# A chunked linear attention with a 4-bit feed-forward: norm offsets made by ScalarE, and the decayed high parts of seven chunks made head by head from the values

## The chip, the cores and the metric

The kernel runs on all 8 cores of one Trainium2 chip. Each core runs the same program on its own data and no core waits for another. The time is the device time of the slowest core, in microseconds (us), as the median of several executions.

## What is computed

A transformer block on x of 2 x 2048 x 512 in float32: a layer norm, a linear attention with 16 heads (4 key and value heads, 128 wide) whose state decays with the distance, an output projection and a residual, then a second layer norm and a feed-forward with 4-bit weights and a low-rank addition. The part that the change touches is the norm and the state:

```python
def _layernorm(x, axis=-1, eps=1e-05):
    m = jnp.mean(x, axis=axis, keepdims=True)
    v = jnp.var(x, axis=axis, keepdims=True)
    return (x - m) / jnp.sqrt(v + eps)
...
def step(kv, inp):
    qi, ki, vi = inp
    scores = jnp.einsum('bhid,bhjd->bhij', qi, ki) * diag[None]
    o_intra = jnp.einsum('bhij,bhje->bhie', scores, vi)
    o_inter = jnp.einsum('bhid,bhde->bhie', qi * q_dec[None, :, :, None], kv)
    kv = blk[None, :, None, None] * kv + jnp.einsum('bhjd,bhje->bhde', ki * k_dec[None, :, :, None], vi)
    return (kv, o_intra + o_inter)
```

The norm is applied as x times rstd plus an offset, where the offset is minus the mean times rstd. The state is a sum over tokens of keys times values, with a decay for each token and head. The kernel puts the decay on the values.

## The kernel before

Each core owns 512 tokens of one sequence (chunks 12 to 15 of a window of 16 chunks of 128 tokens) and computes keys, values and the state over the whole window, so chunks 0 to 11 are a prefix that gives only the state. Every float32 product is made of three TensorE passes: each operand is split into a high part (a rounded copy) and a low part (the full value minus the high part). ScalarE (ACT) makes most high parts and VectorE (DVE) or GpSimd (POOL) the low parts.

Each engine has its program written out by hand, in order, and waits on semaphores. For chunk n of the prefix the steps are:

- DVE `statistics` and `norm_scale` make mean, variance, rstd (`ln_rstd`) and the offset (`ln_nmr`), with ACT `root` in between; for LN_ON_POOL, the groups of chunks 6 and 7 and of 8 and 9, POOL makes them. ACT `normalize(n)` applies them in one pass with two per-partition operands.
- TensorE (PE) transposes x (`transpose_x`, bank_tr), ACT `high_of_transposed` and DVE `low_of_transposed` split it, PE makes `keys(n)` (bank_k; chunk 1 in bank_st) and `values(n)` (bank_v).
- DVE `rotate_keys` writes two products, POOL `add_keys` adds them, ACT `high_keys` and DVE `low_keys` split the sum.
- ACT `copy_values` copies the values to `v_tok`. POOL `decay_values(n, i)` multiplies them by `k_decay`, one column for each head, in three units i: key head 2 with four heads, key head 3 with four heads, and key heads 0 and 1 with the heads whose decay isn't all zero. ACT `high_decayed(n, i)` copies that full product to a high part (one instruction a unit), DVE `low_decayed(n, i)` subtracts. PE `state_sums(n)` multiplies keys and decayed values into the banks bank_st.

There is one buffer for units 0 and 1 and one for unit 2, so chunk n's products wait for chunk n-1's `state_sums`. The live heads of key heads 0 and 1 are 1 in chunks 0 and 1, 2 in chunks 2 to 4, 3 in chunks 5 and 6, and 4 in chunk 7.

PE's order in step n is `keys(n)`, `transpose_x(n + 1)`, `values(n)`, `state_sums(n - 1)`. ACT's is `high_decayed(n - 1, 0..2)`, sometimes `root`, `high_of_transposed` of x of n + 1, `copy_values(n)`, `high_keys(n)`, `normalize(n + 2)`, and in steps 7 to 10 a `high_weight` of one of the first four query pieces, whose low parts POOL makes in the same steps. DVE's is `low_decayed(n - 1, 0)` and (n - 1, 1), `rotate_keys(n)`, `low_decayed(n - 1, 2)`, `low_of_transposed` of x of n + 1, norm work, `low_keys(n)`. After the prefix come the own chunks, 16 queries and attention tasks, the output projection with the second norm, and the feed-forward. The first four query pieces lie in SBUF long before step 4, since their loads stand behind the first x loads on SP's queue. The queue of loads is the same in both kernels.

Of the kernel before, what the change touches and what calls it, by code (L numbers as in the profile page):

```python
# [1283 lines left out]

# [448 lines left out]
```

## Time and profile before

| | us |
|---|---|
| median of 3 executions | 365.89 (365.51 to 378.52) |
| the profiled execution | 366.58 |
| its span on the slowest core (core 6) | 364.8 |
| spans of the 8 cores | 362.0 to 364.8 |
| busy: PE, weight load, DVE | 353.1, 296.7, 282.2 |
| busy: POOL, ACT | 254.5, 188.5 |

The granted TensorE clock is 0.999 to 1.000 on every core. Busy time of an engine is an average over stages with different limits, and PE's own busy time is modelled, so stalls are read from the starts of its matmuls. The slowest core is the one shown everywhere below.

### The profile page before, as it was taken

The numbers are of one execution on the slowest core, as the hardware profiler recorded it, in microseconds if no ns is written. First come the engines' busy times: TensorE is split into PE (matmuls) and PEld (weight loads), VectorE is DVE, ScalarE is ACT, GpSimd is POOL, SyncE is SP. The second block draws the span as 40 slices with busy tenths as digits, with TensorE's granted clock in tenths as the row PEclk, the third lists the DMA queues.
The fourth block names the chain that finished last, engine by engine and source line by source line (L and its number), as shares of the span: only waits on it lengthen the run. The fifth ranks groups of instructions, "written<-read, shape, count | busy, mean of one in ns | idle before, by whom it ended". The sixth has DMA issues, their size and how long they took to land.

```text
span 364.8 us, 5228 instructions; the slowest of 8 cores (362.0 to 364.8 us)
## 1 busy us (share of the span) xinstructions
PE 353.1 (97%) x1744; PEld 296.7 (81%) x1744; DVE 282.2 (77%) x474; ACT 188.5 (52%) x334; POOL 254.5 (70%) x202
## 2 busy tenths in 40 slices
PE   7798999999999999999999999999999999999996
PEld 5687899777788878778888888888898888888884
DVE  4799989999989993987675556646988998889812
ACT  4456665555568766876645555454565324231310
POOL 0365888779978883975742665665278999999950
PEclk9999999999999999999999999999999999999999
DMA  6995000001000230551052312498324898777303
GB/s 154 296 306 190 1 3 0 0 3 58 2 0 0 79 124 1 169 178 63 26 144 88 115 58 86 128 199 203 108 97 140 185 244 190 186 167 180 60 1 115
DMA packets 23659, 39.61 MB, mean 109 GB/s; under 512 B 3152, under 2 KB 5968, under 8 KB 23632
## 3 DMA queue, kind: packets, MB, share of 16 engines
q1 hardware_dynamic: 23632, 39.28, 39.8%
q8 instruction: 14, 0.23, 0.3%
q14 instruction: 13, 0.11, 0.1%
HBM read 38.22 MB, written 1.05 MB: 108 GB/s over the span
## 4 chain that ended last, share of the span: by engine, by line
PE 71%; DVE 15%; issue 4%; ACT 3%; POOL 3%; DMA 2%; SPq 1%; DVEq 0%; POOLq 0%
PE bank_st L197 12%; PE bank_st L199 12%; PE bank_st L198 12%; DVE arena_r L1027 4%; PE bank_tr L737 4%; PE bank_tr L197 3%; PE bank_k L197 3%; PE bank_tr L198 3%; PE bank_tr L199 3%; PE bank_v L199 3%; PE bank_v L197 3%; PE bank_k L199 3%; PE bank_v L198 3%; PE bank_k L198 3%; DMA w_ring<-in_w_attn 2%
## 5 line engine op out<-in xcount | busy, mean ns | idle before, releaser
L1532 POOL TENSOR_TENSOR w_ring_r<-w_ring,w_ring_r 128x512 fp32r<-128x512 f32 (+1 forms) x67 | 92.5, 1395 | 38.5 <-ACT w_ring_r L1296 38.1
L1296 ACT CAST w_ring_r<-w_ring 128x512 fp32r<-128x512 f32 (+1 forms) x71 | 42.0, 607 | 39.7 <-DVE w_ring L1111 36.6
L1570 POOL TENSOR_TENSOR arena<-arena,k_decay 128x512 f32<-128x512 f32 (+3 forms) x52 | 57.9, 1141 | 5.6 <-PE bank_st L199 5.6
L1027 DVE TENSOR_TENSOR arena_r<-arena,arena_r 128x512 fp32r<-128x512 f32 (+6 forms) x42 | 44.7, 1083 | 1.4 <-ACT arena_r L1332 1.0
L1332 ACT CAST arena_r<-arena 128x512 fp32r<-128x512 f32 (+6 forms) x42 | 27.7, 672 | 15.0 <-POOL arena L1570 14.8
L1103 DVE SCALAR_TENSOR_TENSOR w_ring<-arena,w_ring 128x512 f32<-128x512 int32 x26 | 35.3, 1362 | 0.0
L1551 POOL TENSOR_TENSOR arena<-arena,rot 128x384 f32<-128x384 f32 (+1 forms) x16 | 21.7, 1358 | 18.6 <-DVE rot L1013 16.5
L197 PE MATMUL bank_st<-xt_own_r,w_ring_r 128*128 128x512 f32 (+1 forms) x96 | 34.3, 357 | 0.0
L198 PE MATMUL bank_st<-xt_own_r,w_ring_r 128*128 128x512 f32 (+1 forms) x96 | 34.0, 354 | 0.0
L199 PE MATMUL bank_st<-xt_own_r,w_ring_r 128*128 128x512 f32 (+1 forms) x96 | 33.9, 354 | 0.0
L1584 POOL TENSOR_TENSOR rot<-rot,arena 128x512 f32<-128x512 f32 x16 | 20.7, 1295 | 12.7 <-ACT rot L1350 12.6
L1082 DVE TENSOR_TENSOR bank_tr<-bank_tr,arena 128x512 f32<-128x512 f32 x16 | 11.1, 697 | 21.0 <-PE bank_tr L199 21.0
L1603 POOL TENSOR_TENSOR kt_own_r<-kt_own,kt_own_r 128x512 fp32r<-128x512 f32 x16 | 24.5, 1534 | 3.7 <-DVE kt_own_r L1122 3.6
L197 PE MATMUL bank_st<-w_ring_r,arena_r 128*128 128x512 f32 (+1 forms) x68 | 26.5, 390 | 0.3 <-DVE arena_r L987 0.3
L199 PE MATMUL bank_st<-w_ring_r,arena_r 128*128 128x512 f32 (+1 forms) x68 | 26.3, 386 | 0.0
L198 PE MATMUL bank_st<-w_ring_r,arena_r 128*128 128x512 f32 (+1 forms) x68 | 26.2, 386 | 0.0
L1590 POOL TENSOR_TENSOR states_r<-states,states_r 16x512 fp32r<-16x512 f32 x10 | 13.6, 1363 | 17.4 <-ACT states_r L1374 17.0
L1122 DVE CAST kt_own_r<-kt_own 128x512 fp32r<-128x512 f32 x16 | 14.3, 892 | 12.6 <-ACT kt_own L1400 12.6
L197 PE MATMUL bank_st<-arena_r 128*128 128x512 f32 (+3 forms) x52 | 20.6, 396 | 2.4 <-DVE arena_r L1027 1.9
L197 PEld LDWEIGHTS bank_st<-xt_own_r,w_ring_r 128*128 128x128 f32 x96 | 18.1, 189 | 2.8 <-issue 0.3
L199 PEld LDWEIGHTS bank_st<-xt_own_r,w_ring_r 128*128 128x128 f32 x96 | 18.1, 189 | 2.5
L198 PEld LDWEIGHTS bank_st<-xt_own_r,w_ring_r 128*128 128x128 f32 x96 | 18.1, 189 | 2.4
(175 smaller groups left out, 1011.5 us busy)
## 6 DMA issues: line engine op xcount, KB each, us to landing
w_ring<-in_w_attn SPq DMA_DIRECT2D x32, 256.0 KB, 4.2
arena<-in_w_ffn SPq DMA_DIRECT2D x32, 256.0 KB, 4.8
w_ring<-in_w_scale SPq DMA_DIRECT2D x64, 128.0 KB, 4.6
states<-in_lora SPq DMA_DIRECT2D x10, 256.0 KB, 4.4
arena<-in_x SPq DMA_DIRECT2D x4, 512.0 KB, 10.8
w_ring<-in_w_attn SPq DMA_DIRECT2D x8, 192.0 KB, 6.6
arena<-in_x SPq DMA_DIRECT2D x4, 256.0 KB, 6.8
x_own<-in_x SPq DMA_DIRECT2D x2, 512.0 KB, 10.0
```

What stands on the lines that cost most here:

```text
L197: pe.matmul(out, ll, rh, start=first, stop=False, **how)
L198: pe.matmul(out, lh, rl, start=False, stop=False, **how)
L199: return pe.matmul(out, lh, rh, start=False, stop=last, **how)
L1027: dve.tensor_tensor(lo, full, hi.bitcast(F32), ALU.subtract).then_inc(vd_lo_ready, 1)
L1103: dve.scalar_tensor_tensor(w_full(p), stage[u % STAGES].bitcast(I32), CENTER, w_full(p), ALU.subtract, ALU.mult)\
L1296: act.copy(w_hi(p)[:, cols], w_full(p)[:, cols]).then_inc(w_hi_ready, 1)
L1332: act.copy(hi, full).then_inc(vd_hi_ready, 1)
L1532: pool.tensor_tensor(lo, full, hi.bitcast(F32), ALU.subtract).then_inc(w_lo_pool, 1)
L1551: pool.tensor_tensor(k, k, rot_b(n)[:, c0:W], ALU.add).then_inc(k_added, 1)
L1570: ins = pool.tensor_tensor(dst[:, heads, :], v, dec, ALU.mult)
L1584: pool.tensor_tensor(rot_b(hh), rot_b(hh), sin, ALU.mult).then_inc(q_rotated, 1)
L1603: pool.tensor_tensor(lo, full, hi.bitcast(F32), ALU.subtract).then_inc(h_lo_ready, 1)
```

## The change

There are four edits.

1. The offset moves from DVE to ACT. DVE's `norm_scale` ends with rstd. ACT makes minus the mean (`ln_nm`) behind each `root`, and in `normalize` one more small instruction, `ln_nmr` from `ln_rstd` and `ln_nm`, and waits for its own result. This holds for all groups but the two on POOL, those of the second norm included.
2. In chunks 0 to 6 (`headwise`), ACT no longer copies POOL's full product. It multiplies the values itself, a head at a time: 9 instructions of 128 columns in chunks 0 and 1, 10 in chunks 2 to 4, 11 in chunks 5 and 6, 70 in all, in place of 3 a chunk. It waits for the values and for the buffer, not for POOL. DVE's `low_decayed` now waits for both, since POOL still makes the full product.
3. The four low parts of the first query pieces move from POOL (steps 7 to 10) to DVE (steps 5 to 8).
4. Their high parts on ACT move from steps 7 to 10 to steps 4 to 7.

```diff
@@ low parts of weights on DVE
-    LOW_ON_DVE = (0, 1, 3, 6, 7)
+    LOW_ON_DVE = (0, 1, 3, 6, 7, *range(2 * KT, 2 * KT + Q_RING))
...
+    def headwise(n):
+
+        return n < PRE_CHUNKS and first_live[n][1] > 0
...
@@ DVE norm_scale
             for n in group:
-                dve.tensor_scalar(ln_rstd[:, n:n + 1], ln_t0[:, n:n + 1], ln_r0[:, n:n + 1], None, ALU.mult)\
-                   .then_inc(ln_chain, 1)
-            dve.wait_ge(ln_chain, base + 2 + 2 * count)
-            for n in group:
-                ins = dve.tensor_scalar(ln_nmr[:, n:n + 1], ln_mv[:, n, 0:1], ln_rstd[:, n:n + 1], -1.0,
-                                        ALU.mult, ALU.mult)
+                ins = dve.tensor_scalar(ln_rstd[:, n:n + 1], ln_t0[:, n:n + 1], ln_r0[:, n:n + 1], None, ALU.mult)
             ins.then_inc(ln_ready, 1)
@@ DVE low_decayed
             dve.wait_ge(vd_hi_ready, units_until(n, i))
+            if headwise(n):
+                dve.wait_ge(vd_ready, units_until(n, i))
@@ DVE, in step n, behind low_keys(n)
+            if 5 <= n < 5 + Q_RING:
+                low_weight(2 * KT + n - 5)
@@ ACT root
+            act.activation(ln_nm[:, cols], ln_mv[:, cols, 0], ACT.Identity, scale=-1.0).then_inc(ln_nm_ready, 1)
@@ ACT normalize
                 act.wait_ge(ln_ready, on_dve(i))
+                act.wait_ge(ln_nm_ready, on_dve(i))
+                act.activation(ln_nmr[:, n:n + 1], ln_rstd[:, n:n + 1], ACT.Identity, scale=ln_nm[:, n:n + 1])\
+                   .then_inc(ln_nmr_ready, 1)
+                act.wait_ge(ln_nmr_ready, sum(ln_group_of(m) not in LN_ON_POOL for m in range(n + 1)))
@@ ACT high_decayed
+            tile, cols = unit_vd(n, i)
+            if headwise(n):
+
+                act.wait_ge(v_copied, n + 1)
+                if n == 0:
+                    act.wait_ge(decays_loaded, 32)
+                else:
+                    act.wait_ge(sum_ready, units_until(n - 1, i))
+                for g in units(n)[i]:
+                    for h in range(first_live[n][g], GROUP):
+                        at = (g % 2 * GROUP + h) * DH
+                        ins = act.activation(tile[0][:, at:at + DH], v_tok[n % 2][:, g * DH:(g + 1) * DH], ACT.Identity,
+                                             scale=k_decay[:, n, g * GROUP + h:g * GROUP + h + 1])
+                ins.then_inc(vd_hi_ready, 1)
+                return
             act.wait_ge(vd_ready, units_until(n, i))
@@ ACT, in step n, behind normalize(n + 2)
-            if 7 <= n < 11:
-                high_weight(2 * KT + n - 7)
+            if 4 <= n < 4 + Q_RING:
+                high_weight(2 * KT + n - 4)
@@ POOL, in step n
-            if 7 <= n < 11:
-                low_weight(2 * KT + n - 7)
```

The first place is ACT's row in steps 1 and 2 of the program, from `root` of chunk 2 to the second split of a transposed x. Line 1332 is `high_decayed`, 1287 `normalize`, 1324 `copy_values`, 1309 `high_of_transposed`. Before:

```order
L1276 ACTIVATE ln_std<-ln_mv,ln_eps 128x1
L1314 CAST arena_r<-arena 128x384
L1332 CAST arena_r<-arena 128x512
L1287 ACTIVATE arena<-arena,ln_nmr,ln_rstd 128x512
L1332 CAST arena_r<-arena 128x512
L1332 CAST arena_r<-arena 128x128
L1324 COPY arena<-bank_v 128x384
L1309 CAST arena_r<-bank_tr 128x512
```

The same piece in the changed kernel, where 1349 is the head-by-head high part, 1281 `ln_nm`, 1290 `ln_nmr`, 1296 `normalize`, 1333 `copy_values` and 1318 `high_of_transposed`:

```order
L1280 ACTIVATE ln_std<-ln_mv,ln_eps 128x1
L1281 ACTIVATE ln_nm<-ln_mv 128x1
L1323 CAST arena_r<-arena 128x384
L1349 ACTIVATE arena_r<-arena,k_decay 128x128 x4
L1290 ACTIVATE ln_nmr<-ln_rstd,ln_nm 128x1
L1296 ACTIVATE arena<-arena,ln_nmr,ln_rstd 128x512
L1349 ACTIVATE arena_r<-arena,k_decay 128x128 x5
L1333 COPY arena<-bank_v 128x384
L1318 CAST arena_r<-bank_tr 128x512
```

Four instructions stand ahead of the normalization of chunk 2 where one stood, and five ahead of the split of its transposed x where two stood.

The second place is ACT's row in the changed kernel between the normalization in step 4 and the values' copy in step 5, where 1305 is `high_weight`:

```order
L1296 ACTIVATE arena<-arena,ln_nmr,ln_rstd 128x512
L1349 ACTIVATE arena_r<-arena,k_decay 128x128 x10
L1318 CAST arena_r<-bank_tr 128x512
L1333 COPY arena<-bank_v 128x384
L1323 CAST arena_r<-arena 128x384
L1296 ACTIVATE arena<-arena,ln_nmr,ln_rstd 128x512
L1305 CAST w_ring_r<-w_ring 128x512
L1349 ACTIVATE arena_r<-arena,k_decay 128x128 x10
L1318 CAST arena_r<-bank_tr 128x512
```

A weight's high part now stands between the normalization and the ten high parts; before, that place held no weight in steps 4 to 6.

The third place is POOL's row in steps 7 and 8 before the change, where 1551 is `add_keys`, 1570 `decay_values` and 1532 `low_weight`:

```order
L1551 TENSOR_TENSOR arena<-arena,rot 128x384
L1570 TENSOR_TENSOR arena<-arena,k_decay 128x512 x3
L1532 TENSOR_TENSOR w_ring_r<-w_ring,w_ring_r 128x512
L1551 TENSOR_TENSOR arena<-arena,rot 128x512
L1570 TENSOR_TENSOR arena<-arena,k_decay 128x512 x2
```

Behind the change the weight is gone from it:

```order
L1574 TENSOR_TENSOR arena<-arena,rot 128x384
L1593 TENSOR_TENSOR arena<-arena,k_decay 128x512 x3
L1574 TENSOR_TENSOR arena<-arena,rot 128x512
L1593 TENSOR_TENSOR arena<-arena,k_decay 128x512 x2
```

On DVE it stands instead behind `low_keys`, from step 5 on.

## Rows read from the trace of the kernel before

**Rows 1.** Busy time by stretch: us, then PE, PEld, DVE, ACT, POOL.
```profile
65.00:72.00 7.00, 7.00 (x34) 5.68 (x34) 6.86 (x15) 3.94 (x8) 5.92 (x5) 1.00 0.00 0
120.00:240.00 120.00, 119.17 (x577) 99.46 (x576) 83.75 (x127) 73.43 (x131) 74.60 (x59) 1.00 0.34 100
```
**Rows 2.** Waits of PE from 0 to 50 us: total us, times, longest us.
```profile
PE bank_tr L639 <- ACT arena L1287: 1.9, 3, 0.8
```
**Rows 3.** Timeline of PE: start us, us, instruction, idle before it.
```profile
23.75 0.34 PE L197 MATMUL bank_k<-w_ring_r,arena_r 128*128 128x384 f32 x1
...
36.50 0.66 PE L639 MATMUL bank_tr<-ident,arena 128*128 128x128 f32 x4 [0.68 <-ACT arena L1287]
...
72.66 0.39 PE L198 MATMUL bank_st<-arena_r 128*128 128x512 f32 x1
72.89 0.39 PE L199 MATMUL bank_st<-arena_r 128*128 128x512 f32 x1
73.39 0.50 PE L197 MATMUL bank_st<-arena_r 128*128 128x512 f32 x1
...
81.24 0.39 PE L199 MATMUL bank_st<-arena_r 128*128 128x512 f32 x1
82.60 0.33 PE L197 MATMUL bank_st<-arena_r 128*128 128x128 f32 x1 [0.97 <-DVE arena_r L1027]
...
99.17 0.39 PE L199 MATMUL bank_st<-arena_r 128*128 128x512 f32 x1
99.95 0.50 PE L197 MATMUL bank_st<-arena_r 128*128 128x512 f32 x1 [0.39 <-DVE arena_r L1027]
```
**Rows 4.** ACT's instructions by line and shape: busy us, mean ns of one.
```profile
L1332 ACT CAST arena_r<-arena 128x512 fp32r<-128x512 f32 x25 | 15.0, 615 | 5.8 <-POOL arena L1570 5.6
L1287 ACT ACTIVATE arena<-arena,ln_nmr,ln_rstd 128x512 f32<-128x512 f32 x12 | 9.8, 813 | 1.9 <-DVE ln_nmr L964 1.9
...
L1276 ACT ACTIVATE ln_std<-ln_mv,ln_eps 128x1 f32<-128x1 f32 x8 | 2.4, 296 | 5.5 <-DVE ln_mv L937 5.5
```
**Rows 5.** Timeline of ACT, steps 1 and 2.
```profile
19.96 0.62 ACT L1332 CAST arena_r<-arena 128x512 fp32r<-128x512 f32 x1 [0.48 <-POOL arena L1570]
20.48 0.81 ACT L1287 ACTIVATE arena<-arena,ln_nmr,ln_rstd 128x512 f32<-128x512 f32 x1
...
22.28 0.58 ACT L1309 CAST arena_r<-bank_tr 128x512 fp32r<-128x512 f32 x1
...
28.83 0.28 ACT L1332 CAST arena_r<-arena 128x128 fp32r<-128x128 f32 x1
29.01 0.47 ACT L1324 COPY arena<-bank_v 128x384 f32<-128x384 f32 x1
```
**Rows 6.** Timeline of ACT, steps 3 to 5.
```profile
35.63 0.81 ACT L1287 ACTIVATE arena<-arena,ln_nmr,ln_rstd 128x512 f32<-128x512 f32 x1 [0.64 <-DVE ln_nmr L964]
...
46.40 0.52 ACT L1314 CAST arena_r<-arena 128x384 fp32r<-128x384 f32 x1 [2.20 <-POOL arena L1551]
46.82 0.81 ACT L1287 ACTIVATE arena<-arena,ln_nmr,ln_rstd 128x512 f32<-128x512 f32 x1
47.54 0.60 ACT L1332 CAST arena_r<-arena 128x512 fp32r<-128x512 f32 x1
...
50.14 0.58 ACT L1309 CAST arena_r<-bank_tr 128x512 fp32r<-128x512 f32 x1
```
**Rows 7.** Timeline of DVE.
```profile
22.89 0.69 DVE L987 TENSOR_TENSOR arena_r<-bank_tr,arena_r 128x512 fp32r<-128x512 f32 x1
...
27.55 1.49 DVE L1027 TENSOR_TENSOR arena_r<-arena,arena_r 128x512 fp32r<-128x512 f32 x2
...
67.33 0.34 DVE L964 TENSOR_SCALAR ln_nmr<-ln_mv,ln_rstd 128x1 f32<-128x1 f32 x2
...
68.24 3.23 DVE L1027 TENSOR_TENSOR arena_r<-arena,arena_r 128x512 fp32r<-128x512 f32 x2
```
**Rows 8.** Timeline of POOL, a weight's low part behind the decayed values.
```profile
69.18 1.74 POOL L1532 TENSOR_TENSOR w_ring_r<-w_ring,w_ring_r 128x512 fp32r<-128x512 f32 x1
```

More of the change, by code:

```diff
@@ L189, in ln_chain_before @@
 def ln_chain_before(step):
-    counts = {"statistics": lambda i: 2 * len(LN_GROUPS[i]), "scale": lambda i: 2 + 2 * len(LN_GROUPS[i])}
+    counts = {"statistics": lambda i: 2 * len(LN_GROUPS[i]), "scale": lambda i: 2 + len(LN_GROUPS[i])}
     return sum(counts[kind](i) for kind, i in LN_STEPS[:LN_STEPS.index(step)])
@@ L248, in program @@
     ln_mv = area("ln_mv", LN_CHUNKS * 2)[0].rearrange("p (n s) -> p n s", s=2)
-    ln_ve, ln_std, ln_r0, ln_t0, ln_t1, ln_rstd, ln_nmr = (
-        area("ln_" + name, LN_CHUNKS)[0] for name in ("ve", "std", "r0", "t0", "t1", "rstd", "nmr"))
+    ln_ve, ln_std, ln_r0, ln_t0, ln_t1, ln_rstd, ln_nm, ln_nmr = (
+        area("ln_" + name, LN_CHUNKS)[0] for name in ("ve", "std", "r0", "t0", "t1", "rstd", "nm", "nmr"))
     ln_eps, ln_power, ln_zero = (area("ln_" + name, 2)[0] for name in ("eps", "power", "zero"))
@@ L333, in program @@
     xn_ready = sem("xn_ready")
+    ln_nm_ready, ln_nmr_ready = sem("ln_nm_ready"), sem("ln_nmr_ready")
     ln_ve_pool, ln_rstd_pool, ln_mr_pool, ln_ready_pool = (
@@ L1328, in high_decayed @@
         def high_decayed(n, i):
+            tile, cols = unit_vd(n, i)
[12 more added lines that the diff above has]
+                return
             act.wait_ge(vd_ready, units_until(n, i))
-            tile, cols = unit_vd(n, i)
             hi, _, full = (t[:, cols] for t in tile)
```

## The prediction

> **What bounds the kernel now.** I read the busy time by stretch first [rows 1]. From 120 to 240 us PE is busy 119.17 of 120 us, and DVE 83.75 and ACT 73.43, so there PE alone sets the time. In the prefix, at 65 to 72 us, PE is busy all 7.00, but DVE is at 6.86 and POOL at 5.92: three engines run nearly in step, and ACT, with 3.94, is the one with room. The reader is to see that the change can act only in the first 100 us and that it loads ACT, the free engine.
>
> Next come the waits of PE [rows 2]. In the first 50 us the largest is 1.9 us, three transposes that wait for a normalized x of ACT. Later two matmuls wait for DVE's low decayed values, and the starts on PE's timeline give those stalls more exactly than the modelled idle time [rows 3]: matmuls of 512 columns start 0.23 us apart (72.66, 72.89), so 73.39 holds a stall of 0.50 - 0.23 = 0.27, 82.60 one of 1.36 - 0.23 = 1.13, and 99.95 one of 0.78 - 0.23 = 0.55. That is 1.95 us in steps 8 to 12, all that a quicker DVE could win there. Of the early waits, the one at 36.50 is 0.68 us.
>
> **What a head costs on ACT.** The trace has no 128-column ACT instruction with a scale from SBUF, so I bound it. Below: the cast of 128 columns took 0.28 us, and the next instruction started 0.18 behind its start [rows 5]. What an operand adds: the 512-column cast takes 615 ns, the one with two operands (`normalize`) 813 [rows 4], so 0.10 for one. I take 0.28 + 0.10 = 0.38 us long and 0.18 + 0.10 = 0.28 to 0.29 from start to start. Below stays 0.18, above 0.38, where nothing overlaps. Four heads take 1.16 us where a cast held ACT 0.52 (19.96 to 20.48, [rows 5]); ten take 2.9 where casts of 512, 512 and 256 took about 1.36.
>
> The rule that speaks against this is in the Trainium skill, "Advanced Engine Details and Errata", section on the read-write bubble: memory traffic is pipelined within a tile and not between tiles, so large tiles are advised. Taken strictly it gives the upper bound, and the last rival below is what it would cost. In the rows 0.10 of a 0.28 us cast overlaps the next instruction, which doesn't bear the strict reading out.
>
> **Edit 1, the offsets.** Each costs ACT one 128x1 instruction like `root`'s, 296 ns [rows 4], and the wait for it, about 0.35 in front of `normalize`, and `ln_nm` 0.1 to 0.2 behind each root. DVE loses one instruction a chunk, 0.34 for two [rows 7], and ACT may start that much sooner. Net: +0.1 to +0.2 where `normalize` is awaited. In the second norm only one transpose runs close behind it: +0.1.
>
> **Edit 2, early steps.** In step 1 the four heads of unit 0 can start some 0.55 us sooner than the cast at 19.96, at 19.41, when `high_keys(0)` is issued; they hold ACT to 20.57. With the offset, `normalize(2)` goes from 20.48 to 20.92. Then five heads (1.45) stand where two casts took 0.71, so the split of x of chunk 2 goes from 22.28 to about 23.45. DVE's low part follows it, 22.89 to 24.05, and `keys(2)` starts behind that: 23.75 to 24.75, **+1.0**. There DVE has no work to put in front. In step 3, `normalize(4)` at 35.63 [rows 6] gets ten heads and the offset in front, 2.9 - 1.36 + 0.35 = 1.9 more, and loses ACT's waits there, 0.64 on DVE and by my estimate some 0.6 on POOL: +0.65, on a queue that is 0.8 late. So the transposes at 36.50 move to about 37.95, **+1.45 in all**. Step 4 gives 0.25 back, since ACT then starts the heads where it had waited for POOL: **+1.2**.
>
> **Edits 2 and 4, steps 5 to 7.** ACT runs from `high_keys(4)` at 46.40 to the x split at 50.14, 3.74 us [rows 6]. Now: 0.42 + 0.72 + 0.51 (weight) + 2.9 = 4.55, +0.8. With 11 heads it is +0.9 in each of the next two. These 2.6 us don't all reach PE: `high_keys(4)` is then only 0.75 late, and POOL's own norm work ahead of `add_keys` takes up as much again in step 7. Following the chain (ACT's split, DVE's low x, PE's keys), `keys(6)` is +1.3, `keys(7)` +1.7, `keys(8)` **+1.95**. DVE's wait for POOL (edit 2) costs nothing here: POOL starts its products when `add_keys` ends, and even at the 1.74 us of its slowest 512-column pass [rows 8] two are done at 3.5 us, while ACT's second unit ends at 0.42 + 0.72 + 0.51 + 2 x 1.16 = 3.97.
>
> **Edit 3.** DVE gets four low parts. Two 512-column ones took 1.49 us at 27.55 and 3.23 at 68.24 [rows 7], so one is 0.75 to 1.6; I take 0.7 to 1.0. In steps 5 to 7 it lies where DVE now waits for ACT, at no cost; without that cover each would cost its length. In step 8 it is paid. POOL loses four of 1.74 us [rows 8], and where one ran beside `low_decayed` (69.18 to 70.92 beside 68.24 to 71.47, and so again a step later) I credit DVE 1.6 - 0.75 = 0.85. That about pays for the low part it gets.
>
> **Where the slip goes.** From step 8 chunks have a whole 512 columns, PE is the longer one, and ACT copies as before. PE comes 1.95 late, DVE only about 0.6 late (it passed `rotate_keys(8)` 0.8 late), and the next offset it no longer makes is another 0.33. So DVE's results lie ready where PE used to stall, and the stalls of 1.95 us shrink: I take 1.7 as recovered. Nothing later waits on ACT.
>
> **Sum.** +1.0 + 0.45 - 0.25 + 0.75 - 1.7 + 0.1 = **+0.35 us** on the profiled 366.58, which is 366.9. The profiled execution lies 0.7 above the median of 365.89, so against the median it is 366.2; with the rounding of a path that only grows by queueing I say **366.3 us**.
>
> **Rivals.**
> - ACT has room and the slip doesn't come (a head near 0.18): then only the stalls leave, and edit 3 wins up to 1.4 of the 1.95 us: 364.5. For it: ACT is busy 3.94 of 7, and no longer waits for POOL. Against: the x splits stand behind the heads in ACT's order, whatever its mean load.
> - The slip stays: DVE in steps 8 to 11 remains the bound, as its two low parts and the added weight still meet POOL, and nothing is given back. 365.9 + 1.95 + 0.1 = 367.9. For it: DVE is busy 6.86 of 7 from 65 to 72 us. Against: it had been waited for only at three matmuls.
> - The change does not do what it says: DVE still needs POOL's full product, so where POOL is last, taking the cast out of the chain gains nothing. That is in the forecast for steps 5 to 7, where it gives no gain at all; alone it would give 365.9 to 366.0.
> - Slower: heads don't overlap, 0.38 to 0.39 each. Then ten heads take 1.0 us more in front of each x split, about 6.4 us over the seven chunks (0.9, 0.5, 1.0 and four times 1.0), with little to recover: 365.9 + 0.35 + 6.4 = 372.7, up to 374.3 with the slip kept (1.95 - 0.35 more). It is over 2% from about 0.39 a head. The short cast's own overlap speaks against it.
>
> **How the numbers follow.** Forecast 0.5 (365.4 to 367.4), no slip 0.2, slip kept 0.2, change without effect 0.05, unoverlapped heads 0.05. The range of 8 in 10 leaves out the last, and half of the gain's far end: 364.4 to 369.0, where the top allows a head of 0.33 (half of the 6.4 is 3.2). A measurement of this kernel can tell 2%, 7.3 us, from no change. Under 358.6 nothing leads, since all PE waits in the prefix together are under 6 us: 0.01. Over 373.2 only the last rival: 0.04. Within: 0.95.
>
> **What the new profile would show.** Heads at L1349 of 0.38 us, 0.29 apart; `keys(2)` near 24.75, the transposes of x of chunk 4 near 37.95, `keys(8)` some 1.95 later than now, and the matmul at 99.95 only some 0.3 later. ACT over 6 of 7 us in steps 4 to 7, with DVE waits on L1349 in place of ACT's on POOL. PE's stalls at steps 9 and 11 gone or under 0.3. POOL's busy time down by some 6 us, DVE's changed by under 2. It is wrong if a head takes 0.38 apart, if PE's early waits shrink, or if the stalls of steps 9 and 11 stand as they were.

## The result, and the profile after

| | before | after |
|---|---|---|
| median of 12 executions, us | 366.05 | 367.81 (367.38 to 369.74) |
| the profiled execution, us | 366.58 | 368.22 |
| its span on the slowest core (core 6), us | 364.8 | 366.4 |

The ratio after to before is 1.0055, 95% interval 1.0039 to 1.0072: slower by 1.8 us, within 2%, as forecast, and 1.5 us above the predicted 366.3. Here and below a median is of all executions, while ratios and the core spans quoted with the experiments leave out executions that were disturbed (some at 390 to 410 us), so a ratio can differ a little from the quotient of two medians.

The page of the changed kernel, engine busy times (before: 353.1, 296.7, 282.2, 188.5, 254.5):

```profile
PE 353.3 (96%) x1744; PEld 296.3 (81%) x1744; DVE 278.9 (76%) x462; ACT 203.2 (55%) x411; POOL 247.7 (68%) x198
```

The groups by line and shape, the heads and the weights' low parts on DVE (columns as in [rows 4]):

```profile
L1349 ACT ACTIVATE arena_r<-arena,k_decay 128x128 fp32r<-128x128 f32 x70 | 21.5, 389 | 0.0
L976 DVE TENSOR_TENSOR w_ring_r<-w_ring,w_ring_r 128x512 fp32r<-128x512 f32 x4 | 5.2, 1310 | 0.0
```

A head takes 0.389 us. A weight's low part takes 1.31 on DVE, where it had cost POOL 1.74.

PE's timeline on core 6, the places that answer to [rows 3]:

```profile
25.23 0.44 PE L197 MATMUL bank_k<-w_ring_r,arena_r 128*128 128x384 f32 x1 [0.17 <-DVE arena_r L987]
...
38.03 0.66 PE L644 MATMUL bank_tr<-ident,arena 128*128 128x128 f32 x4 [1.38 <-ACT arena L1296]
...
68.44 0.47 PE L197 MATMUL bank_k<-w_ring_r,arena_r 128*128 128x512 f32 x1
...
84.23 0.33 PE L197 MATMUL bank_st<-arena_r 128*128 128x128 f32 x1 [0.28 <-DVE arena_r L1029]
...
101.58 0.50 PE L197 MATMUL bank_st<-arena_r 128*128 128x512 f32 x1 [0.42 <-DVE arena_r L1029]
```

`keys(2)` is 1.48 later than before, of which about 0.45 is not the change's: on this core the first weight landed later, so that ACT's first cast started at 12.04 instead of 11.60. The transposes of x of chunk 4 are 1.53 later, with a wait of 1.38 where 0.68 stood, and `keys(8)` comes 2.72 later (68.44 against 65.72). The stall of 1.13 at step 9 is down to 0.44 (84.23 follows a start at 83.56: 0.67 - 0.23); the one of step 11 still stands (101.58 follows a start at 100.78: 0.80 - 0.23 = 0.57, before 0.55).

ACT's timeline, the two places of the order rows and [rows 5, 6]:

```profile
19.83 1.28 ACT L1349 ACTIVATE arena_r<-arena,k_decay 128x128 fp32r<-128x128 f32 x4
21.02 0.28 ACT L1290 ACTIVATE ln_nmr<-ln_rstd,ln_nm 128x1 f32<-128x1 f32 x1
21.33 0.81 ACT L1296 ACTIVATE arena<-arena,ln_nmr,ln_rstd 128x512 f32<-128x512 f32 x1
...
23.87 0.58 ACT L1318 CAST arena_r<-bank_tr 128x512 fp32r<-128x512 f32 x1
...
48.15 0.60 ACT L1305 CAST w_ring_r<-w_ring 128x512 fp32r<-128x512 f32 x1
48.66 3.04 ACT L1349 ACTIVATE arena_r<-arena,k_decay 128x128 fp32r<-128x128 f32 x10
51.61 0.56 ACT L1318 CAST arena_r<-bank_tr 128x512 fp32r<-128x512 f32 x1
...
55.71 3.33 ACT L1349 ACTIVATE arena_r<-arena,k_decay 128x128 fp32r<-128x128 f32 x11
```

Four heads took 1.28 us and eleven 3.33, so they start (3.33 - 0.39) / 10 = 0.29 apart. From `high_keys(4)` (47.02) to the x split (51.61) ACT now needs 4.59 us, before 3.74.

**A measure free of the first loads.** How early `keys(1)` starts differs by core and by execution: at 15.27 to 16.89 us in the profile before, at 16.21 to 19.36 in e6. So I compare, below, the time from the start of `keys(n)` on PE to the start of `keys(n + 1)`, n = 1 to 11, each the median over the eight cores of one profiled execution of each kernel. These are worked out from starts on PE's timeline; the last column is `keys(1)` to `keys(12)`. From `query(0)` on, every kernel of this study takes 226.3 to 226.5 us.

| n | 1 | 2 | 3 | 4 | 5 | 6 | 7 | 8 | 9 | 10 | 11 | 1 to 12 |
|---|---|---|---|---|---|---|---|---|---|---|---|---|
| before | 6.86 | 7.61 | 7.42 | 7.23 | 6.48 | 6.54 | 6.69 | 8.47 | 8.35 | 8.35 | 9.37 | 83.33 |
| after | 7.88 | 7.04 | 7.99 | 6.50 | 7.05 | 7.21 | 7.41 | 8.07 | 8.84 | 8.37 | 9.33 | 85.70 |
| e1 edit 1 | 7.17 | 7.19 | 7.20 | 7.14 | 6.47 | 6.54 | 6.61 | 8.47 | 8.38 | 8.34 | 9.38 | 82.90 |
| e2 edit 2 | 7.55 | 6.94 | 7.68 | 7.15 | 6.53 | 6.70 | 6.82 | 8.47 | 8.35 | 8.35 | 9.35 | 83.89 |
| e3 edits 3, 4 | 6.86 | 7.60 | 7.42 | 7.23 | 6.46 | 7.00 | 7.41 | 8.08 | 8.84 | 8.36 | 9.36 | 84.60 |
| e4 edits 1, 2 | 7.89 | 7.04 | 7.99 | 6.50 | 6.54 | 6.70 | 6.82 | 8.47 | 8.38 | 8.36 | 9.35 | 84.04 |
| e5 edits 1, 2, 4 | 7.88 | 7.04 | 8.00 | 6.50 | 7.06 | 7.21 | 7.19 | 8.47 | 8.35 | 8.34 | 9.37 | 85.40 |
| e6 cast in the gap | 7.88 | 7.05 | 7.99 | 6.50 | 6.54 | 7.06 | 7.40 | 8.07 | 8.84 | 8.37 | 9.34 | 85.05 |
| e7 weights late | 7.18 | 7.19 | 7.19 | 7.13 | 6.46 | 6.54 | 6.61 | 8.07 | 8.30 | 8.34 | 8.72 | 81.75 |
| e8 unit 2 only | 7.16 | 7.20 | 7.20 | 7.13 | 6.47 | 6.53 | 6.62 | 8.47 | 8.38 | 8.35 | 9.37 | 82.88 |
| e9 POOL late | 6.86 | 7.59 | 7.41 | 7.22 | 6.47 | 6.54 | 6.69 | 8.08 | 8.30 | 8.34 | 8.71 | 82.22 |
| e10 edit 1, POOL late | 7.17 | 7.19 | 7.20 | 7.13 | 6.46 | 6.55 | 6.62 | 8.08 | 8.30 | 8.34 | 8.74 | 81.78 |
| e11 edits 1, 2, POOL late | 7.88 | 7.04 | 7.99 | 6.50 | 6.53 | 6.69 | 6.82 | 8.07 | 8.30 | 8.34 | 8.75 | 82.92 |

The change costs 85.70 - 83.33 = 2.37 us: +0.29 in steps 1 to 4, +1.96 in steps 5 to 7, and about nothing in steps 8 to 11, where -0.40 in step 8 and +0.49 in step 9 cancel. On cores 4 and 6 step 9 took 9.55 before, while the other six took 8.35. The profiled execution's time grew less than 2.37, by 1.64, for that reason: core 6, the slowest, had that longer step, so its `keys(1)` to `keys(12)` grew by 1.18 only (84.55 to 85.73), and the later first loads added 0.45.

The same trace shows what goes with the longer step. Before, `low_decayed(8, 0)` and `(8, 1)` on core 0 and on core 6:

```profile
75.36 2.33 DVE L1027 TENSOR_TENSOR arena_r<-arena,arena_r 128x512 fp32r<-128x512 f32 x2
```

```profile
77.32 3.23 DVE L1027 TENSOR_TENSOR arena_r<-arena,arena_r 128x512 fp32r<-128x512 f32 x2
```

POOL's weight pass started 1.75 after the pair's start on core 0 (77.11), when the pair was nearly done, and 0.94 after it on core 6 (78.26). With `low_keys(8)` ahead of it (0.68 and 0.97) the way to the next rotation took 2.86 us on core 0 and 4.04 on core 6: one program, one step, 1.18 apart, as different passes of DVE and POOL met. In e1, e2, e4, e5 and e8, which keep POOL's weight there, no core has it (8.33 to 8.39), so it comes and goes; how often isn't shown.

A row of the table is one execution, so I also compare the median core span over many executions. It grew by 2.3 us from the kernel before to the changed one (363.2 to 365.5), and beside the kernel before, run in the same round, it changed by -0.4 (e1), +0.5 (e2), +1.3 (e3), +0.7 (e4), +2.2 (e5), +1.8 (e6), +3.2 (e7), -0.2 (e8), -1.0 (e9), -1.5 (e10) and -0.3 (e11). That agrees with the changes in the last column within 0.3 us; e7 loses in later steps, as told there.

### The profile page after: what moved, and what is told of

It reads as the page before. It is cut to its first block, busy times and chain, and to the rows that moved or that the text cites. A ratio compares the mean times of both kernels' runs of the same rounds, so it can differ in the third digit from the quotient of the medians.

```text
span 366.4 us, 5347 instructions; the slowest of 8 cores (364.9 to 366.4 us)
## 1 busy us (share of the span) xinstructions
PE 353.3 (96%) x1744; PEld 296.3 (81%) x1744; DVE 278.9 (76%) x462; ACT 203.2 (55%) x411; POOL 247.7 (68%) x198
## 3 DMA queue, kind: packets, MB, share of 16 engines
HBM read 38.22 MB, written 1.05 MB: 107 GB/s over the span
## 4 chain that ended last, share of the span: by engine, by line
PE 68%; DVE 16%; issue 5%; ACT 5%; POOL 2%; DMA 2%; SPq 1%; DVEq 0%; ACTq 0%; POOLq 0%
PE bank_st L197 12%; PE bank_st L199 11%; PE bank_st L198 11%; PE bank_tr L742 4%; DVE arena_r L1029 3%; PE bank_tr L197 3%; PE bank_v L197 3%; PE bank_tr L198 3%; PE bank_v L199 3%; PE bank_tr L199 3%; PE bank_v L198 3%; PE bank_k L197 2%; PE bank_k L199 2%; PE bank_k L198 2%; DMA w_ring<-in_w_attn 2%
## 5 line engine op out<-in xcount | busy, mean ns | idle before, releaser
L1555 POOL TENSOR_TENSOR w_ring_r<-w_ring,w_ring_r 128x512 fp32r<-128x512 f32 (+1 forms) x63 | 85.9, 1378 | 39.0 <-ACT w_ring_r L1305 38.6
L1029 DVE TENSOR_TENSOR arena_r<-arena,arena_r 128x512 fp32r<-128x512 f32 (+6 forms) x42 | 38.8, 941 | 2.8 <-ACT arena_r L1349 2.4
L1349 ACT ACTIVATE arena_r<-arena,k_decay 128x128 fp32r<-128x128 f32 x70 | 21.5, 389 | 0.0
L1355 ACT CAST arena_r<-arena 128x512 fp32r<-128x512 f32 (+3 forms) x21 | 16.3, 799 | 8.5 <-POOL arena L1593 8.5
L197 PEld LDWEIGHTS bank_st<-xt_own_r,w_ring_r 128*128 128x128 f32 x96 | 18.1, 189 | 2.9 <-issue 0.3
L199 PEld LDWEIGHTS bank_st<-xt_own_r,w_ring_r 128*128 128x128 f32 x96 | 18.1, 188 | 2.5
```

Of the source, the lines that this page charges most:

```text
L197: pe.matmul(out, ll, rh, start=first, stop=False, **how)
L199: return pe.matmul(out, lh, rh, start=False, stop=last, **how)
L1029: dve.tensor_tensor(lo, full, hi.bitcast(F32), ALU.subtract).then_inc(vd_lo_ready, 1)
L1349: ins = act.activation(tile[0][:, at:at + DH], v_tok[n % 2][:, g * DH:(g + 1) * DH], ACT.Identity, scale=k_decay[:, n, g * GROUP + h:g * G ...
L1555: pool.tensor_tensor(lo, full, hi.bitcast(F32), ALU.subtract).then_inc(w_lo_pool, 1)
```

## The experiments

**e1, edit 1 alone.** The changed kernel with edits 2 to 4 undone:

```diff
-        return n < PRE_CHUNKS and first_live[n][1] > 0
+        return False
@@ DVE, ACT
-            if 5 <= n < 5 + Q_RING:
-                low_weight(2 * KT + n - 5)
-            if 4 <= n < 4 + Q_RING:
-                high_weight(2 * KT + n - 4)
+            if 7 <= n < 11:
+                high_weight(2 * KT + n - 7)
@@ POOL
+            if 7 <= n < 11:
+                low_weight(2 * KT + n - 7)
```

> Edit 1 alone on the kernel before: ACT makes the norm offsets, with its wait for its own result; high parts are casts and the weights lie where they were. Queue theory (the time is lost because ten or eleven head-by-head instructions stand in ACT's order ahead of the split of x): the offsets cost at most 0.35 us where normalize is awaited and save DVE 0.33 a group, so 365.8 to 366.4 against 366.05, ratio 0.999 to 1.001. Offset theory (ACT's wait for itself is on the path of every chunk): it alone gives most of the loss, 367.3 or more. I hold the first.

Measured: 366.11 us, ratio 1.0004 (0.9984 to 1.0025); `keys(1)` to `keys(12)` falls by 0.43. ACT's small instruction costs what was forecast in step 1 (+0.31), but steps 2 to 4 give back 0.41, 0.22 and 0.09. Part of it is DVE's lost instruction (a row of 0.21 for one chunk, 0.34 for two). In step 2 more comes from which passes meet. There DVE's 128-column low part took 1.05 before, and 0.43 in e1 (core 0 of each; the other cores agree within 0.02):

```profile
21.88 1.05 DVE L1027 TENSOR_TENSOR arena_r<-arena,arena_r 128x128 fp32r<-128x128 f32 x1
```

```profile
23.42 0.43 DVE L1029 TENSOR_TENSOR arena_r<-arena,arena_r 128x128 fp32r<-128x128 f32 x1
```

Before, two POOL products had started just ahead of it (21.74, 2.08 for both); in e1 they had started 0.76 us ahead of it (22.66, 2.09 for both). So 0.43 is what edit 1 gave in this schedule, and no fixed worth of an instruction on DVE. The tail, 226.3 us, is unchanged: the second norm costs nothing.

**e2, edit 2 alone.** As e1, with the heads in place and the offsets as before:

```diff
-        return False
+        return n < PRE_CHUNKS and first_live[n][1] > 0
@@ DVE norm_scale
+                ins = dve.tensor_scalar(ln_nmr[:, n:n + 1], ln_mv[:, n, 0:1], ln_rstd[:, n:n + 1], -1.0,
+                                        ALU.mult, ALU.mult)
```

> Edit 2 alone on the kernel before: high parts head by head in chunks 0 to 6, offsets on DVE, weights in steps 7 to 10 on ACT and POOL. Queue theory: the early slip stays (keys(2) about 0.8 late, transposes of x of chunk 4 about 1.1 late), steps 5 to 7 slip less without the weight's 0.5 us, stalls of steps 8 to 11 stay; 367.0 to 367.8, ratio 1.003 to 1.005. Weight theory (the four low parts on DVE, 1.3 to 1.5 us each beside POOL, cause the loss): 366.0, ratio 1.000.

Measured: 367.05 us, ratio 1.0025 (1.0000 to 1.0050); +0.56 on the path: +0.69 in step 1, +0.26 in step 3, +0.34 in steps 5 to 7, and the rest back in steps 2 and 4. So the heads cost 0.56 without the offsets on ACT and 1.14 with them (e4 against e1); edit 1 gains 0.43 without the heads and costs 0.15 beside them (e4 against e2).

**e3, edits 3 and 4 alone.** The kernel before with

```diff
-    LOW_ON_DVE = (0, 1, 3, 6, 7)
+    LOW_ON_DVE = (0, 1, 3, 6, 7, *range(2 * KT, 2 * KT + Q_RING))
@@ DVE, ACT (and nothing on POOL)
+            if 5 <= n < 5 + Q_RING:
+                low_weight(2 * KT + n - 5)
-            if 7 <= n < 11:
-                high_weight(2 * KT + n - 7)
+            if 4 <= n < 4 + Q_RING:
+                high_weight(2 * KT + n - 4)
```

> Edits 3 and 4 alone on the kernel before: the first four query pieces are split in steps 4 to 7 on ACT and 5 to 8 on DVE, high parts of the values are casts, offsets on DVE. Queue theory: ACT has 3 of 7 us free, so its weight delays nothing; DVE pays up to 1.3 us in steps 5 to 8 where it has no idle time, and gains where POOL's pass is gone. I expect 365.5 to 366.5, ratio 0.998 to 1.001. Weight theory: DVE was at 6.9 of 7 us, four passes of 1.3 to 1.5 us give 367.5 or more, ratio 1.004.

Measured: 368.03 us, ratio 1.0052 (1.0028 to 1.0075), in time not to be told from the whole change. The path is 1.27 longer: +0.46 and +0.72 in steps 6 and 7, -0.39 in step 8, +0.49 in step 9. So DVE's new passes are not covered where ACT has no heads, and the time lies above the 365.5 to 366.5 that I had expected. DVE's timeline of e3, core 0, step 6 (L1026 is `low_keys`, L981 the weight, L1034 `low_decayed`, L1016 `rotate_keys`):

```profile
54.47 0.83 DVE L1026 TENSOR_TENSOR arena_r<-arena,arena_r 128x384 fp32r<-128x384 f32 x1 [0.86 <-ACT arena_r L1323]
55.23 1.52 DVE L981 TENSOR_TENSOR w_ring_r<-w_ring,w_ring_r 128x512 fp32r<-128x512 f32 x1
56.67 1.91 DVE L1034 TENSOR_TENSOR arena_r<-arena,arena_r 128x512 fp32r<-128x512 f32 x2
58.51 0.55 DVE L1016 TENSOR_TENSOR arena<-bank_k,arena 128x384 f32<-128x384 f32 x1
```

The same place before, core 6:

```profile
53.12 0.84 DVE L1021 TENSOR_TENSOR arena_r<-arena,arena_r 128x384 fp32r<-128x384 f32 x1 [0.85 <-ACT arena_r L1314]
54.35 2.29 DVE L1027 TENSOR_TENSOR arena_r<-arena,arena_r 128x512 fp32r<-128x512 f32 x2 [0.39 <-ACT arena_r L1332]
56.56 0.55 DVE L1011 TENSOR_TENSOR arena<-bank_k,arena 128x384 f32<-128x384 f32 x1
```

DVE waited here twice, 0.85 and 0.39. But the weight is queued behind `low_keys`, so the 0.85 lies ahead of it and stays (0.86 in e3); only the 0.39 can be filled. From the start of `low_keys` to `rotate_keys` it was 3.44 us and is now 4.04.

**e4, edits 1 and 2.** The changed kernel with edits 3 and 4 undone:

```diff
-    LOW_ON_DVE = (0, 1, 3, 6, 7, *range(2 * KT, 2 * KT + Q_RING))
+    LOW_ON_DVE = (0, 1, 3, 6, 7)
@@ DVE
-            if 5 <= n < 5 + Q_RING:
-                low_weight(2 * KT + n - 5)
@@ ACT (and POOL's low_weight as before)
-            if 4 <= n < 4 + Q_RING:
-                high_weight(2 * KT + n - 4)
+            if 7 <= n < 11:
+                high_weight(2 * KT + n - 7)
```

> Edits 1 and 2 without 3 and 4: offsets on ACT and heads in chunks 0 to 6, weights left in steps 7 to 10 on ACT and POOL. Queue theory: the whole early slip (keys(2) +1.0, x of chunk 4 +1.45), in steps 5 to 7 each 0.5 us less than in the changed kernel as no weight stands ahead of the heads, and POOL's pass back beside DVE in steps 8 and 9, so the stalls stay: 367.3 to 368.0, ratio 1.003 to 1.006. Weight theory: 366.0 to 366.3. If the weight in ACT's order ahead of the heads is the larger part of the 1.9 us slip of steps 5 to 7, keys(8) is here 1.2 us late and not 2.7.

Measured: 366.64 us, ratio 1.0020 (1.0002 to 1.0038); the path is +0.71, and 1.14 above e1's. That lateness of 1.14 us arrives at step 8, and from there on every step is as long as in e1 (8.47, 8.38, 8.36, 9.35 beside 8.47, 8.38, 8.34, 9.38): nothing is given back. The time lies between the two that I had set against each other, and under the 367.3 to 368.0 that I expected, as the slip of the heads at `keys(5)` is only 0.33.

**e5, low parts back on POOL.** The changed kernel with edit 3 undone, so ACT keeps heads and early weights:

```diff
-    LOW_ON_DVE = (0, 1, 3, 6, 7, *range(2 * KT, 2 * KT + Q_RING))
+    LOW_ON_DVE = (0, 1, 3, 6, 7)
@@ DVE
-            if 5 <= n < 5 + Q_RING:
-                low_weight(2 * KT + n - 5)
@@ POOL
+            if 7 <= n < 11:
+                low_weight(2 * KT + n - 7)
```

> The changed kernel with edit 3 alone undone: POOL makes the four low parts in steps 7 to 10 again, while ACT still makes their high parts in steps 4 to 7. Read as the time between the starts of keys(1) and keys(12): 85.70 us in the changed kernel, 83.33 before, 84.04 with edits 1 and 2 alone. If DVE's four low parts cost by themselves what edits 3 and 4 added alone (steps 6, 7 and 9 longer by 0.46, 0.72, 0.49), it falls to about 84.6: step 5 stays at 7.05 (ACT's weight ahead of the heads), step 7 goes from 7.41 to about 7.1, step 9 from 8.84 to 8.4. If ACT's queue is the bound in steps 5 to 7, as I forecast, steps 6 and 7 stay at 7.2 and 7.4 and it stays above 85.2. Time 366.8 to 367.3 in the first case.

Measured: 368.79 us, ratio 1.0055 (1.0034 to 1.0076); 85.40 on the path. Step 6 is 7.21, as in the whole change, without any weight on DVE. DVE's timeline of e5 in step 6, core 7:

```profile
58.61 0.70 DVE L1029 TENSOR_TENSOR arena_r<-arena,arena_r 128x512 fp32r<-128x512 f32 x1 [1.57 <-ACT arena_r L1347]
59.78 0.69 DVE L1029 TENSOR_TENSOR arena_r<-arena,arena_r 128x512 fp32r<-128x512 f32 x1 [0.48 <-ACT arena_r L1347]
```

and the same place in the changed kernel, core 6:

```profile
55.37 1.53 DVE L976 TENSOR_TENSOR w_ring_r<-w_ring,w_ring_r 128x512 fp32r<-128x512 f32 x1
57.02 1.87 DVE L1029 TENSOR_TENSOR arena_r<-arena,arena_r 128x512 fp32r<-128x512 f32 x2
```

Where ACT is late with its heads, DVE waits 1.57 and 0.48, and the weight's 1.53 fits into that. So steps 6 and 7 have two chains of nearly the same length, ACT's heads with the cast ahead of them and DVE's own passes. Either lengthens the step alone (e5, e3), and they don't add. Beside e5, edit 3 costs 0.00 in step 6, 0.22 in step 7 and 0.49 in step 9, and gives 0.40 in step 8.

**e6, ACT's weight cast in the gap.** The changed kernel with the cast ahead of `high_keys`, where ACT waited 1.43 to 1.52 us for `add_keys`:

```diff
             copy_values(n)
+            if 4 <= n < 4 + Q_RING:
+                high_weight(2 * KT + n - 4)
             if n < CHUNKS - 1:
                 high_keys(n)
...
-            if 4 <= n < 4 + Q_RING:
-                high_weight(2 * KT + n - 4)
```

> The changed kernel with ACT's four weight high parts issued ahead of high_keys, in steps 4 to 7 as before, where ACT waits 1.2 to 1.5 us for add_keys, and no longer ahead of the heads. DVE's four low parts stay. Queue theory for step 5: its extra 0.5 us (7.05 against 6.54 without the weight) goes, since the weight then lies in idle time. Steps 6, 7 and 9, if DVE is the bound there, stay at 7.0 to 7.2, 7.4 and 8.8. keys(1) to keys(12): 85.0 to 85.3; time some 0.5 us under the changed kernel. If all of steps 5 to 7 were ACT's queue it falls to 84.2.

Measured: 368.97 us, ratio 1.0071 (1.0041 to 1.0101). The path is 0.65 shorter than after, 0.51 of it in step 5 (6.54, as in e4). The ratio doesn't show that gain: its interval overlaps the changed kernel's, and is too wide for 0.65 us; the median core span is 0.55 us shorter. ACT's timeline of e6, core 4:

```profile
47.49 0.62 ACT L1305 CAST w_ring_r<-w_ring 128x512 fp32r<-128x512 f32 x1
49.03 0.51 ACT L1323 CAST arena_r<-arena 128x384 fp32r<-128x384 f32 x1 [0.91 <-POOL arena L1574]
49.45 0.81 ACT L1296 ACTIVATE arena<-arena,ln_nmr,ln_rstd 128x512 f32<-128x512 f32 x1
50.16 3.02 ACT L1349 ACTIVATE arena_r<-arena,k_decay 128x128 fp32r<-128x128 f32 x10
```

The cast now lies in the wait for POOL. Step 5 of the whole change was the cast's place in the row, 0.51 us; steps 6 and 7 stay (7.06, 7.40), since there DVE's chain remains.

**e7, weights late.** Edit 1 without heads, with ACT's casts in steps 11 to 14 and DVE's low parts in steps 12 to 15:

```diff
@@ DVE, step n
+            if n == PRE_CHUNKS:
+                low_weight(2 * KT)
...
+            low_weight(2 * KT + n - PRE_CHUNKS)
@@ ACT, step n
+            if PRE_CHUNKS - 1 <= n < CHUNKS - 1:
+                high_weight(2 * KT + n - PRE_CHUNKS + 1)
```

> Edit 1, no heads, and the first four query weights moved to the own chunks: high parts on ACT in steps 11 to 14, low parts on DVE in steps 12 to 15, where DVE waits 0.8 us a step for PE. If DVE's low parts hurt only because steps 5 to 9 have no DVE idle time, this costs nothing: keys(1) to keys(12) 82.9 as with edit 1 alone, and steps 12 to 15 stay at 9.3; time 365.3 to 366.0, ratio 0.998 to 1.000. If such a part costs its 0.7 to 1.5 us anywhere, steps 12 to 15 grow to 9.8 and the time is over 367.

Measured: 369.27 us, ratio 1.0070 (1.0028 to 1.0111). To `keys(12)` it is the shortest, 81.75, 1.15 under e1: steps 8, 9 and 11 lose 0.40, 0.08 and 0.66 once POOL has no weight in them. But steps 13 to 15 take 10.95, 10.84 and 10.82 where 9.27, 9.17 and 9.30 stood, since DVE has no room in the own chunks. I had expected no cost there, so this one missed. DVE's timeline there, core 7:

```profile
119.15 1.33 DVE L1021 TENSOR_TENSOR arena_r<-arena,arena_r 128x512 fp32r<-128x512 f32 x1
120.40 1.52 DVE L976 TENSOR_TENSOR w_ring_r<-w_ring,w_ring_r 128x512 fp32r<-128x512 f32 x1
121.85 1.28 DVE L1046 TENSOR_TENSOR bank_st<-bank_st,block_decay 128x512 f32<-128x512 f32 x2
123.05 2.12 DVE L1029 TENSOR_TENSOR arena_r<-arena,arena_r 128x1024 fp32r<-128x1024 f32 x1
```

**e8, heads in unit 2 only.** As e1, with

```diff
-    def headwise(n):
-        return n < PRE_CHUNKS and first_live[n][1] > 0
+    def headwise(n, i):
+        return i == 2 and n < 5
```

> Edit 1, weights as before, and the head-by-head high part only for unit 2 (key heads 0 and 1, one or two heads) of chunks 0 to 4; units 0 and 1 are casts of POOL's product. ACT's time grows by at most 0.3 us a chunk and its wait for POOL's third product goes. If the count of instructions ahead of the splits of x is what the heads cost, this costs under 0.2 us in all and may win 0.1 to 0.3 in steps 2 and 3: keys(1) to keys(12) 82.6 to 83.0. If it is the scaled form itself or the wait for two engines on DVE, it shows a part of the 0.7 us of edits 1 and 2, 83.3.

Measured: 365.39 us, ratio 0.9995 (0.9972 to 1.0017), 82.88 on the path beside e1's 82.90. One or two heads in place of a cast of 128 or 256 columns cost nothing and win nothing.

**e9, POOL's weights late, alone.** The step that e7 suggested, as one edit of the kernel before:

```diff
@@ POOL
-            if 7 <= n < 11:
-                low_weight(2 * KT + n - 7)
+        for i in range(Q_RING):
+            low_weight(2 * KT + i)
         for hh in range(AHEAD):
             turn_query(hh)
```

> The kernel before with one thing moved: GpSimd makes the four low parts of the first query pieces behind the whole chunk loop, ahead of its first rotated query, instead of one in each of steps 7 to 10. Nothing else changes, no offsets and no heads on ScalarE. Theory (the passes of GpSimd delay VectorE's low decayed values where both run, and that is what the moved weights can give back, whoever makes them): the periods of steps 8, 9 and 11 shrink as in the run with all weights late, 8.47 to 8.07, 8.35 to 8.30 and 9.37 to 8.72, 1.1 us together, and steps 13 to 15 stay at 9.2 to 9.3, since GpSimd stands idle for 6.8 us before its first rotated query and a pass takes 1.3 to 1.7 us. keys(1) to keys(12) goes from 83.3 to 82.2, the time from about 366.0 to 364.9, ratio 0.997. Rival (the gain of the late run came from VectorE's own changed order and its missing offset, not from GpSimd's free steps): 83.3 stays, ratio 1.000. Rival on the other side (the four passes run into the first rotated query and the queries wait): query(0) to the end grows from 226.4 by 1 us or more, ratio 1.003.

Measured: 365.00 us, ratio 0.9983 (0.9970 to 0.9997); 82.22 on the path, 1.11 less, in steps 8, 9 and 11 as expected. The rival that gave the gain to DVE's own changed order falls.

**e10, edit 1 with POOL's weights late.** As e1, with the edit of e9 on POOL.

> Edit 1 (offsets on ScalarE) together with GpSimd's four low parts moved behind the chunk loop, high parts of these weights as in the kernel before, no heads on ScalarE. Theory (the two gains lie in different steps, 0.4 us in steps 1 to 4 and 1.1 us in steps 8 to 11): keys(1) to keys(12) 82.90 - 1.15 = 81.8, time about 364.5 beside 366.0, ratio 0.996. Rival (offsets give VectorE what GpSimd's free steps give it, so only one of them counts): 82.2, ratio 0.997 to 0.998, like the kernel with the move alone.

Measured: 363.31 us (363.20 to 363.85), ratio 0.9956 (0.9943 to 0.9969): faster than both kernels. The path is 81.78, 1.55 less than before, and e1's 0.43 and e9's 1.11 make 1.54, so the two gains add. POOL's timeline of e10, core 6, in its former pause ahead of the first rotated query (L1605):

```profile
131.12 1.29 POOL L1572 TENSOR_TENSOR arena<-arena,rot 128x512 f32<-128x512 f32 x1 [0.18 <-DVE rot L1013]
132.38 6.02 POOL L1553 TENSOR_TENSOR w_ring_r<-w_ring,w_ring_r 128x512 fp32r<-128x512 f32 x4
139.23 1.29 POOL L1605 TENSOR_TENSOR rot<-rot,arena 128x512 f32<-128x512 f32 x1 [0.84 <-ACT rot L1371]
```

The four passes take 6.02 us of the pause, and 0.84 of it is left.

**e11, edits 1 and 2 with POOL's weights late.** As e4, with the edit of e9 on POOL.

> Edits 1 and 2 (offsets, and the decayed high parts head by head in chunks 0 to 6) with GpSimd's four low parts moved behind the chunk loop and the high parts of these weights as in the kernel before. Theory (the slip of the heads in steps 1 to 4 is not given back by any slack later, it stays whole): keys(1) to keys(12) is 84.04 - 1.1 = 82.9, 1.1 above the same kernel without heads, ratio about 0.999. Rival (with DVE freed of GpSimd's passes in steps 7 to 10, a late TensorE finds results ready and part of the slip is given back): the difference to the kernel without heads falls from 1.1 to 0.6 or less, ratio 0.997.

Measured: 364.78 us, ratio 0.9992 (0.9974 to 1.0011); 82.92, which is 1.14 above e10, exactly e4's distance to e1. The slip of the heads stays whole even where DVE is freed of POOL's weight passes.

## Why the prediction was right or wrong

The predicted 366.3 was 1.5 us low; the range and the class held. By its steps:

- **A head on ACT** (0.38 long, 0.28 to 0.29 apart): 0.389 and 0.29. Right.
- **Edit 1** (+0.1 to +0.2 where awaited, +0.1 in the tail): wrong in sign by itself, where it gives 0.43 over steps 1 to 4 (e1); beside the heads, as in this change, it costs 0.15 (e4 against e2), in the forecast range. The tail costs nothing.
- **Edit 2 early.** `keys(2)` +1.0: +1.02 by the medians. Transposes of chunk 4 +1.45: on core 6 1.53 - 0.45 = 1.08, and +1.02 at `keys(4)`. Two terms were mis-sized: the further 0.45 up to chunk 4 was 0.06 at most, and step 4 gives back 0.73 (7.23 to 6.50) where I had said 0.25. So +0.29 is left at `keys(5)` and not +1.2. I had laid the 0.25 to ACT starting its heads sooner; the rows show DVE instead. Before, its low keys and the first of its decayed pair met POOL's products (38.97 to 42.88); now the products end at 43.12, as these passes begin. Before, core 6:

```profile
41.48 0.92 DVE L1021 TENSOR_TENSOR arena_r<-arena,arena_r 128x384 fp32r<-128x384 f32 x1
42.32 1.70 DVE L1027 TENSOR_TENSOR arena_r<-arena,arena_r 128x512 fp32r<-128x512 f32 x2
```

and after, core 6, where the two rows are 0.39 and 0.41 shorter:

```profile
43.05 0.53 DVE L1021 TENSOR_TENSOR arena_r<-arena,arena_r 128x384 fp32r<-128x384 f32 x1
43.49 1.29 DVE L1029 TENSOR_TENSOR arena_r<-arena,arena_r 128x512 fp32r<-128x512 f32 x2
```

  That this depends on the meeting and not on the heads alone is seen in e1 and e2 (core 0): there these two passes are as short (0.53 and 1.28), but a 1024-column low part of DVE ahead of them takes 2.00 and 2.02 where it took 1.33 before and 1.36 after, and step 4 keeps its 7.14 and 7.15.

- **Edits 2 and 4, steps 5 to 7** (+0.75): +1.96. The queue was costed rightly (4.55 us said, 4.59 measured), but I let some 1.85 of the added 2.6 us be swallowed, and only 0.6 was. Heads alone cost 0.07, 0.16 and 0.21 in these steps (e4 against e1), and the weight's cast ahead of them 0.52, 0.51 and 0.37 (e5 against e4).
- **Edit 3** (no cost in 5 to 7, paid back in 8): nearly right beside heads (0.00 and 0.22 against e5), and wrong by itself (e3). The cover that I named was a wait which the heads had only just made. Step 9 I had left out: POOL is free of its weight there, but DVE's fourth low part makes the step 0.49 longer.
- **Where the slip goes** (1.7 us of stalls recovered): this step failed, and it decided the sum. 1.13 of the 1.95 us was a stall of cores 4 and 6, absent on the other six. Steps 8 to 11 together are 0.07 longer by the medians, and 1.10 shorter on core 6, which had that stall. Its absence from the changed kernel can't be put down to the change, since e1, e2, e4, e5 and e8 keep POOL's weight and don't have it either. And a late PE doesn't find results ready: e4 against e1 and e11 against e10 carry 1.14 us through steps 8 to 11 unchanged, and the stall of step 11 stands at 0.57. I had DVE passing `rotate_keys(8)` 0.8 late. Its timeline before, core 6:

```profile
67.59 0.73 DVE L1021 TENSOR_TENSOR arena_r<-arena,arena_r 128x384 fp32r<-128x384 f32 x1
68.24 3.23 DVE L1027 TENSOR_TENSOR arena_r<-arena,arena_r 128x512 fp32r<-128x512 f32 x2
71.40 0.68 DVE L1011 TENSOR_TENSOR arena<-bank_k,arena 128x512 f32<-128x512 f32 x1
```

and after:

```profile
66.22 0.54 DVE L1011 TENSOR_TENSOR arena<-bank_k,arena 128x384 f32<-128x384 f32 x1
...
69.94 1.10 DVE L1021 TENSOR_TENSOR arena_r<-arena,arena_r 128x384 fp32r<-128x384 f32 x1
70.96 1.52 DVE L976 TENSOR_TENSOR w_ring_r<-w_ring,w_ring_r 128x512 fp32r<-128x512 f32 x1
72.41 1.28 DVE L1029 TENSOR_TENSOR arena_r<-arena,arena_r 128x512 fp32r<-128x512 f32 x2
73.62 0.67 DVE L1011 TENSOR_TENSOR arena<-bank_k,arena 128x512 f32<-128x512 f32 x1
```

  `rotate_keys(8)` goes from 71.40 to 73.62, 2.22 late, nearly as late as PE's 2.72. From the low part of x of chunk 7 (60.27) to that of chunk 8 (67.68) DVE is busy for 7.41 us without a gap, and `keys(7)` and `keys(8)`, which wait for these two passes, start 7.41 apart: DVE sets step 7. My reading is that PE, DVE, POOL and ACT wait for each other in a ring, so that a delay moves all of them and leaves the stalls as they are. The two pairs of kernels fit that for steps 8 to 11; that it holds in general is not shown, and in steps 2 to 4 a shift did change what DVE's passes cost.
- **The signs.** Of the signs that I named, POOL's busy time fell by 6.8 as said. DVE's fell by 3.3 and not by under 2, ACT was busy 5.48 of 7 us from 51 to 58 and not over 6, and the matmul at 99.95 came 1.63 later and not 0.3. The stall of step 11 standing as it was had been named as a sign of being wrong, and it stood.
- **The rivals.** "The slip stays" gave 367.9, for a measured 367.81. Its reason, DVE as the bound with the added weight, is what steps 7 and 9 show; that its number fits so closely is partly luck, as it was built on the same mis-sized +1.95. "No slip", "without effect" and "heads don't overlap" fall by the table and by the 0.29 of a head.

The two errors in sizes (0.9 too much in steps 1 to 4, 1.2 too little in 5 to 7) nearly cancelled, which was luck: the forecast of +1.95 at `keys(8)` met +2.25. The missing recovery is most of the rest.

## What to carry to other kernels

In a ring of engines that wait for each other, don't count on a later engine to absorb a delay: test by two kernels that differ only in lateness. Look on all cores whether a stall is there before you promise to win it back. Don't add up what edits gave one at a time: the heads cost 0.56 or 1.14 us, depending on where the offsets were made. And when work has to be moved between two engines that slow each other, try first to move it in time (here into a pause of 6.8 us on the same engine, -1.1 us) instead of to the other engine (+1.3 us, with ACT's casts moved too).
